# One wait for each of four turned-row transfers, in place of one wait for all four

## The edit

The wait for the old buffer's grams moves into the loop over the four transfers. Before, all four waited for (n - 1) * 4 grams, n being the group loaded. Now transfer j waits for (n - 2) * 4 + j + 1 grams, so transfer 3 waits for the same number as before, and transfers 0 to 2 for three, two and one fewer.

```diff
             def x0r_group(t, g):
 
                 n = t * GROUPS + g
-                if not (isinstance(n, int) and n < 2):
-                    sp.wait_ge(gram_made, (n - 1) * SLOTS_G)
                 for j in range(SLOTS_G):
+                    if not (isinstance(n, int) and n < 2):
+                        sp.wait_ge(gram_made, (n - 2) * SLOTS_G + j + 1)
                     sp.dma_start(x0r[:, g % 2, j, 0:FIELDS],
                                  rows[g, 0:FIELDS, j * ROWS:(j + 1) * ROWS].rearrange("f r -> r f"),
                                  allow_slow_non_contiguous=True
```

## What the kernel has to compute

```python
e = jnp.stack([tbl_0[ids[:, 0]], ..., tbl_38[ids[:, 38]]], axis=1)   # 1024 x 39 x 16
x0 = xk = e
for W in (f0, f1, f2):                       # each has 128 output maps
    z = jnp.einsum('bfd,bgd->bfgd', x0, xk).reshape(b, f * g, d)
    xk = jnp.einsum('bpd,pm->bmd', z, W)
    outs.append(xk)
z = jnp.sum(jnp.concatenate(outs, axis=1), axis=-1)                  # 1024 x 384
h = jnp.concatenate([z, dense_ctx], axis=1)
h = jnp.maximum(h @ W_top1 + b_top1, 0.0)
h = jnp.maximum(h @ W_top2 + b_top2, 0.0)
y = h @ W_top3
```

## The kernel as it stood

| | |
|---|---|
| time, median of 3 | 1290.36 us (1290.07 to 1292.35) |
| the profiled execution | 1288.41 us, span 1286.6 us |
| TensorE busy | 1247.6 us (97%) |
| VectorE busy | 1019.2 us (79%) |
| ScalarE busy | 1009.6 us (78%) |
| GpSimd busy | 921.7 us (72%) |
| x0r transfers | 124, of 19.5 KB each, median 12.3 us from issue to landing |
| the hardware DMA queue that carries them | 772452 packets, 79.80 MB, 48.3% of the 16 engines' time |

### Its profile

One profiled execution on the slowest core, in us unless ns is written; L12 is line 12 of the kernel. 1 busy time (PEld: TensorE's weight loads), 2 busy tenths in 40 slices (PEclk: granted clock), 3 DMA queues, 4 the chain that ended last, 5 costly groups with the idle time before them and its releaser, 6 DMA issues. The chain is left out here.

```text
span 1286.6 us, 21096 instructions
## 1 busy us (share of the span) xinstructions
PE 1247.6 (97%) x5624; PEld 985.3 (77%) x5624; DVE 1019.2 (79%) x769; ACT 1009.6 (78%) x3636; POOL 921.7 (72%) x962
## 2 busy tenths in 40 slices
PE   6887999999999999999999999999999999999998
PEld 6566777877787777877787777877778777877777
DVE  2576887788968888788877988788887898688991
ACT  2576887798868888788878889788887888788951
POOL 7787788768787787768887688868787688852200
PEclk9999999999999999999999999999999999999999
DMA  6636655455564555545554555545554546542300
GB/s 186 139 14 110 108 73 73 72 72 48 44 68 64 72 72 73 72 22 61 66 73 71 71 72 57 40 53 72 72 73 71 72 22 64 66 70 3 42 17 1
DMA packets 782919, 83.35 MB, mean 65 GB/s; under 512 B 760698, under 2 KB 767200, under 8 KB 782592
## 3 DMA queue, kind: packets, MB, share of 16 engines
q1 hardware_dynamic: 772452, 79.80, 48.3%
q0 software_dynamic: 10240, 2.58, 2.0%
q10 hardware_dynamic: 156, 0.24, 0.1%
HBM read 74.37 MB, written 8.20 MB: 64 GB/s over the span
## 5 line engine op out<-in xcount | busy, mean ns | idle before, releaser
L524 ACT ACTIVATE scaled<-ring,x0r 128x128 f32<-128x128 f32 x3456 | 961.1, 448 | 206.8 <-PE ring L804 182.5
L676 DVE TENSOR_REDUCE x<-scaled 128x64 f32<-128x2560 f32 x256 | 718.9, 2809 | 0.1
L800 PE MATMUL ring<-W1h,x1h 128*128 128x512 f32 (+1 forms) x1280 | 569.9, 445 | 16.5 <-ACT scaled L524 7.6
L804 PE MATMUL ring<-W1h,x1l 128*128 128x512 f32 (+1 forms) x1280 | 496.2, 388 | 0.0
L801 PE MATMUL ring<-W1l,x1h 128*128 128x512 f32 (+1 forms) x1280 | 494.8, 387 | 0.0
L659 DVE TENSOR_TENSOR scaled<-ring,x0r 128x512 f32<-128x512 f32 x384 | 263.3, 686 | 212.1 <-PE ring L804 197.5
L380 POOL DMA_INDIRECT emb<-in_tables,idx x320 | 310.6, 971 | 79.9 <-issue 74.4
L800 PEld LDWEIGHTS ring<-W1h,x1h 128*128 128x128 f32 x1280 | 241.3, 189 | 102.6 <-ACT scaled L524 21.5
L389 POOL TENSOR_TENSOR shifted<-shifted 117x512 f32<-117x512 f32 (+1 forms) x217 | 281.0, 1296 | 23.8 <-DMA shifted<-rows 22.4
L801 PEld LDWEIGHTS ring<-W1l,x1h 128*128 128x128 f32 x1280 | 241.9, 189 | 60.2 <-issue 20.7
L804 PEld LDWEIGHTS ring<-W1h,x1l 128*128 128x128 f32 x1280 | 240.6, 188 | 50.0 <-DVE x1l L639 0.4
(11 more groups left out here) (75 smaller groups left out, 418.7 us busy)
## 6 DMA issues: line engine op xcount, KB each, us to landing
shifted<-rows SPq DMA_DIRECT2D x64, 468.0 KB
shifted<-rows SPq DMA_DIRECT2D x32, 702.0 KB
shifted<-rows SPq DMA_DIRECT2D x93, 78.0 KB
rows<-emb SPq DMA_DIRECT2D x96, 72.0 KB
emb<-in_tables,idx POOLq DMA_INDIRECT x320
W<-in_w SPq DMA_DIRECT2D x2, 2496.0 KB, 12.6
x0r<-rows SPq DMA_DIRECT2D x124, 19.5 KB, 12.3
WT_raw<-in_wt SPq DMA_DIRECT2D x1, 768.0 KB, 10.5
```

What stands on the lines that cost most here:

```text
L524: last = nc.scalar.activation(scaled[:, i % 2, pair, :, j2], ring[u % RING][:, (f - a) * CROSS:(f - a + 1) * CROSS], ACT.Copy, scale=x0r[: ...
L676: nc.vector.tensor_reduce(x2[:, i % X2_RING, cols], scaled[:, i % 2, :, cols, :].rearrange("p q m j -> p m q j"), AX.XY, ALU.add).then_inc ...
L800: nc.tensor.matmul(dst, x1h[:, g % 2, c], W1h[:, w], start=True, stop=False)
L804: nc.tensor.matmul(dst, x1l[:, g % 2, c], W1h[:, w], start=False, stop=True).then_inc(unit_made, 1)
```

## Forecast, written ahead of the run

TensorE was taken to bound the steady tiles; 0 us there, 0 to 0.5 us gained at the start and 0 to 1 us at the end turned 1290.36 into about 1289.9 us, range 1287.3 to 1292.0.

## Timing with the edit

Slower: a run takes 0.99% more time than it did.

| | before | after |
|---|---|---|
| time, median of 4 | 1290.21 us (1289.68 to 1292.35) | 1304.53 us (1296.50 to 1307.92) |
| ratio, 95% interval | | 1.0099 (1.0050 to 1.0148) |
| span of the profiled execution | 1286.6 us | 1294.7 us |
| TensorE busy | 1247.6 us | 1248.2 us |
| TensorE busy from 400 to 1100 us | 698.1 us | 691.0 us |

The kernel became slower by 1.0%. The profiled execution after the change is its fastest, 1296.50 us, so its trace shows only the smaller part of the loss: 8.1 us against the profiled execution before, 1288.41 us.

A forecast was written before the change was run, and what follows sets the result against it.

The forecast's parts named there:

- the 0 us put on the steady tiles: Steady tiles: the change in time there was put at 0 us in the sum.
- TensorE bounds the steady tiles (398.84 of 400 us busy).: Steady tiles, 400 to 800 us: TensorE sets the time, busy 398.84 of 400 us at full clock.
- The gated transfers start up to 6.9 us earlier, and GpSimd's wait for x0r, 118.6 us, largely goes.: x0r transfers: the first three start at once, a group's x0r completes up to 6.9 us earlier, removing much of GpSimd's wait.
- lies beside the path: about 0 us of the time: Steady tiles: GpSimd's removed wait for x0r lies off the path that sets the time, worth about 0 us.
- ScalarE has about 60 us to spare in 400.: Steady tiles, 400 to 800 us: VectorE and ScalarE each have about 60 us to spare.
- The 6.5 us pause in the first tile isn't held by the gate and stays.: First tile, before group 2: no gram held those transfers, so TensorE's 6.5 us pause behind ScalarE stays.
- The strongest way to the other side: First two tiles: small x0r packets delay shifted transfers or gathers, adding two thirds of 6.5 us, 1294.5 us; slower 0.06.
- 0 to 1 us gained in the last tile, by how GpSimd's casts fall on VectorE's work.: Last tile: earlier weights change only how GpSimd's casts fall on VectorE's work, gaining 0 to 1 us.

## Afterwards

### Why the prediction was wrong

The prediction was 1289.9 us, no change that counts; measured were 1304.53 us against 1290.21 us before the change. The step that failed is the 0 us put on the steady tiles, where a shorter wait of GpSimd moved large transfers in time.

**The main cause.** ScalarE's loop over the tiles jumps back once a tile, and the fetch of its instructions goes through the same DMA engines as the data. The change let the large shifted load of one group per tile (three transfers, 1.6 MB) start some 11 us earlier, so that it was in flight at that very moment. ScalarE's pause at the jump went from between 0.9 and 1.3 us to between 3.3 and 5.2 us, and what exceeds about 2.1 us stopped TensorE, which had no slack. In two profiled executions the four tiles in the middle took 9.5 and 12.8 us longer. With the change kept and ScalarE's loop written out the kernel took 1286.51 us; with the loop kept and that load, and the x0r transfers queued behind it, held back until ScalarE had passed the jump, 1287.84 us, against 1289.02 us before the change. With only the x0r transfers behind the load held back it took 1297.15 us, so most of the delay comes from the load. Whether the x0r packets add to it is open: the changed kernel itself, run again, took 1300.81 us, and the intervals overlap.

- *TensorE bounds the steady tiles (398.84 of 400 us busy).* Right, and it is why a pause of 1.2 to 3.1 us at a boundary comes back in the time in full, with some 0.6 us more for the slow start behind it.
- *The gated transfers start up to 6.9 us earlier, and GpSimd's wait for x0r, 118.6 us, largely goes.* The wait went to 22.9 us. The size of the shift was missed: at one boundary the x0r transfers began at 492.20 us and no longer at 507.12 us, 14.9 us earlier, since the store and the loads ahead of them had moved too. And a wait of GpSimd for TensorE's grams grew from 18.8 to 122.5 us.
- *That wait "lies beside the path: about 0 us of the time".* This step failed: the term put at 0 us measured 9.5 and 12.8 us in the two profiled executions. GpSimd's wait was itself beside the path, but it was what kept the gathers, the store and the shifted load in their place, as the traces before and after show. At the boundary near 496 us the large load went out at 501.90 us before the change and at 490.86 us after it, with ScalarE's jump at 495.6 and 496.9 us. The prediction counted an idle time as worth nothing without asking where the transfers would land once it was gone.
- *ScalarE has about 60 us to spare in 400.* Right as a mean and of no use at the jump: the slack there was 2.1 us, of which 0.9 to 1.3 us were already taken.
- *The 6.5 us pause in the first tile isn't held by the gate and stays.* Right: that pause was 7.3 us after the change, and TensorE waited 8.3 us behind ScalarE from 100 to 200 us, against 7.6 us.
- *The strongest way to the other side: small x0r packets delay the shifted transfers or the gathers in the first two tiles, 1294.5 us.* That the time went up as this rival said was luck, as what delays what was wrong: a large load delayed instructions, not small packets data, and at the second to fifth jump, from the end of the third tile on. (Its sum is off by a little as well: two thirds of 6.5 us on 1290.36 us make 1294.7 us.) At the first jump the large load came too late to matter: it was issued from 348.33 us on, and ScalarE started again at 349.41 us after 0.94 us.
- *0 to 1 us gained in the last tile, by how GpSimd's casts fall on VectorE's work.* The traces agree. The changed kernel came to the tower 10.8 us behind and ended 8.1 us behind. Of the difference, 1.0 us was made up where an instruction of VectorE was shorter, 0.72 us and no longer 1.70 us, in the rows below. Another 1.5 us came with the clock, and not from the change as far as any run shows: its mean was 0.83 from 1265 to 1275 us in the execution before, and 1.00 in the same part of the one after.

That instruction of VectorE, before the change and after it:

```profile
1210.61 1.70 DVE L684 TENSOR_TENSOR pairs_l<-S,pairs_h 128x512 fp32r<-128x512 f32 x1
```

```profile
1221.41 0.72 DVE L684 TENSOR_TENSOR pairs_l<-S,pairs_h 128x512 fp32r<-128x512 f32 x1
```

On the jump, the Trainium skill, "Runtime: NRT & Kernel Launch", section "Instruction fetch mechanics", says that a taken branch whose target isn't held makes the engine fetch it by DMA before it can go on, and that straight-line code is fetched ahead.

### What to carry to other kernels

An idle time off the critical path can be what holds large transfers in a harmless place. Before taking such a wait out, follow what it releases (here gathers, then a store, then a 1.6 MB load) to where it lands, and compare that with the moments at which a bounding or nearly bounding engine needs the DMA engines for itself, the jump of a long loop first of all. If it lands there, hold that one transfer past the jump, or write out the loop of the engine concerned. Both took the loss away here. Turning the order of the transfers round, x0r ahead of the load, did not: GpSimd then waited for the load, and the kernel took 1343.24 us.

### What the runs showed of the hardware

- A loop's jump stops ScalarE for 0.9 to 1.1 us with the DMA engines idle, for 0.9 to 1.4 us and once 2.3 us with small packets in flight, and for 2.5 to 5.2 us with a large load in flight, with no data waited for. The profile shows no such cause: it names VectorE, TensorE or "issue". The instruction queue's packets in the microseconds around it do.
- Behind a pause of 1.2 to 2.5 us at full clock, TensorE lost some 0.6 us more, since its next matmuls started up to 0.47 us apart in place of 0.23 us.
- After a pause of TensorE of 3.09 us the granted clock was 0.67 and 0.65 in the next two stretches of 5 us. After one of 1.87 us in another run it was 0.66 in one stretch, and with pauses of 2.05 and 2.49 us it stayed 1.00.
- Four executions of the changed kernel spread over 11.4 us (1296.50 to 1307.92 us), those of the kernel before beside them over 2.7 us, and 25 later ones of that kernel over 7.1 us.
- The other queue of instruction blocks, q8 (19 packets), was silent while the loops went round, from some 340 to 1100 us, while ScalarE's q14 fetched throughout. Whose q8 is was not tested.
